# Waits for the weighted values placed ahead of the transposes, and the first group's queries laid out by ScalarE

### What does this kernel compute?

```python
def _L0_conv_ref(x, wq, bq, wk, bk, wv, bv, wo, bo):
    q = x @ wq.T + bq ; k = x @ wk.T + bk ; v = x @ wv.T + bv
    ...
    k_unf = _unfold(k) ; v_unf = _unfold(v)          # 49 shifted copies
    logits = jnp.einsum('ndhw,ndkhw->nkhw', q, k_unf) * scale
    attn = jax.nn.softmax(logits, axis=1)
    out = jnp.einsum('nkhw,ndkhw->ndhw', attn, v_unf)
    ...
    return out @ wo.T + bo

x = x + _L0_conv_ref(_ln_c(x), ...)
t = t + _L0_ffn_ref(_ln_t(t), ...)                   # 8 experts, the top 2 of each token
```

### Which lines change?

TensorE's waits for `turned_probabilities_kept`, `heads_low` and `v_rows_loaded` of the weighted values stand ahead of the transposes of the same step, instead of between the transposes and the weighted values. Group 0 of `q_bd` is written by ScalarE straight out of PSUM, with one instruction for each head whose scale and bias are zero for the channels of other heads; group 1 still goes by `q_sb` and GpSimd, now in step 1 instead of step 2. `q_bd` has three buffers instead of two, and the counts of the semaphores follow. Two small tables (`own_scale`, `own_bias`) are made once at the start.

```diff
-        q_bd = sb("q_bd", [P, 2, G, NT, HG, QQ])
+        q_bd = sb("q_bd", [P, 3, G, NT, HG, QQ])
+        own_scale = sb("own_scale", [P, HG])
+        own_bias = sb("own_bias", [P, G, HG])
...
         @block.tensor
...
-                            for count in due(q_spread, j.lin(G, G)):
+                            for count in due(q_spread, j.lin(1, 1)):
...
-                                    qs = q_bd[:, j.parity, g, 2 * pair + t].rearrange("p h q -> p (h q)")
+                                    qs = q_bd[:, j.c % 3, g, 2 * pair + t].rearrange("p h q -> p (h q)")
...
                         for count in due(turned_probabilities_kept, b.lin(BATS, kb - 1)):
                             pe.wait_ge(turned_probabilities_kept, count)
+                    w, kw = lag(j, k, 4)
+                    if w.inside:
+                        for count in due(turned_probabilities_kept, w.lin(BATS, kw + 1)):
+                            pe.wait_ge(turned_probabilities_kept, count)
+                        for count in due(heads_low, w.lin(BATS, kw - 1)):
+                            pe.wait_ge(heads_low, count)
+                        if kw % G == 0:
+                            loads = (NB + 1) * (w.c // NB) + w.c % NB + 3
+                            for count in due(v_rows_loaded[kw // G], 16 * ROWS * loads):
+                                pe.wait_ge(v_rows_loaded[kw // G], count)
+                    if b.inside:
                         for u in range(UNITS[kb // G]):
                             mm = pe.transpose(ps_t[kb % 2][0:KK, u, :], s_sb[:, kb, u, :], id_sb[:, :])
                         mm.then_inc(probabilities_turned, 1)
 
                     b, kb = lag(j, k, 4)
                     if b.inside:
-                        for count in due(turned_probabilities_kept, b.lin(BATS, kb + 1)):
-                            pe.wait_ge(turned_probabilities_kept, count)
-                        for count in due(heads_low, b.lin(BATS, kb - 1)):
-                            pe.wait_ge(heads_low, count)
-                        if kb % G == 0:
-                            loads = (NB + 1) * (b.c // NB) + b.c % NB + 3
-                            for count in due(v_rows_loaded[kb // G], 16 * ROWS * loads):
-                                pe.wait_ge(v_rows_loaded[kb // G], count)
...
+                dve.tensor_scalar(own_scale[:], own_sb[:], SCALE, None, ALU.mult).then_inc(mask_cast, 1)
+                dve.wait_ge(mask_cast, 2)
+                for g in range(G):
+                    dve.tensor_scalar(own_bias[:, g], own_sb[:], bq_sb[:, g:g + 1], None, ALU.mult).then_inc(mask_cast, 1)
...
         @block.scalar
...
-                        for count in due(q_spread, j.lin(G, G)):
+                        for count in due(q_spread, j.lin(1, 1)):
                             act.wait_ge(q_spread, count)
-                        for g in range(G):
+                        for count in due(scores_made, j.lin(BATS)):
+                            act.wait_ge(scores_made, count)
+                        for g in range(1):
+                            for hh in range(HG):
+                                mm = act.activation(q_bd[:, n2.c % 3, g, :, hh, :], ps_qk[:, g].rearrange("p (t q) -> p t q", t=NT),
+                                                    ACT.Identity, bias=own_bias[:, g, hh:hh + 1], scale=own_scale[:, hh:hh + 1])
+                        for g in range(1, G):
                             mm = act.activation(q_sb[:, n2.parity, g], ps_qk[:, g], ACT.Identity, bias=bq_sb[:, g:g + 1], scale=SCALE)
                         mm.then_inc(q_kept, 1)
...
         @block.gpsimd
...
-                    if k in (1, 2) and n1.inside:
-                        g = k - 1
+                    if k == 1 and n1.inside:
+                        g = 1
...
-                        for count in due(scores_made, j.lin(BATS), pool):
+                        for count in due(scores_made, j.lin(BATS, -BATS), pool):
                             pool.wait_ge(scores_made, count)
                         pool.tensor_tensor(
-                            q_bd[:, n1.parity, g],
+                            q_bd[:, n1.c % 3, g],
```

More of the change, by code:

```diff
@@ L306, in build @@
         q_kept = sem("q_kept", NBANDS)
-        q_spread = sem("q_spread", G * NBANDS)
+        q_spread = sem("q_spread", NBANDS)
         v_made = sem("v_made", NBANDS)
@@ L433, in load_tables @@
                 sp.dma_start(low_in[:], lower).then_inc(weights_loaded, 16)
-                sp.dma_start(own_sb[:], own).then_inc(weights_loaded, 16)
             n_vz = 16 * 4
@@ L475, in body @@
                     sp.dma_start(id_sb[:], ident).then_inc(projections_loaded, 16)
+                    sp.dma_start(own_sb[:], own).then_inc(projections_loaded, 16)
                     for dst, src in ((bq_sb, bq), (bk_sb, bk)):
@@ L584, in _ @@
         def _(pe):
-            for count in due(projections_loaded, 16 * 8):
+            for count in due(projections_loaded, 16 * 9):
                 pe.wait_ge(projections_loaded, count)
@@ L622, in body @@
                         if j.c == 0 and k == 0:
-                            for count in due(weights_loaded, 16 * 12):
+                            for count in due(weights_loaded, 16 * 11):
                                 pe.wait_ge(weights_loaded, count)
                             pe.wait_ge(projection_weights_low, 5)
-                            pe.wait_ge(mask_cast, 3)
+                            pe.wait_ge(mask_cast, 6)
                         for count in due(exponentials_made, j.lin(BATS, k - 1)):
@@ L1141, in _ @@
                 act.copy((wq, wk_, wv, wo)[n][0][:], w_raw[:, n]).then_inc(projection_weights_high, 1)
-            act.wait_ge(mask_cast, 1)
+            act.wait_ge(mask_cast, 4)
             def body(j):
@@ L1298, in body @@
                         pool.tensor_tensor(rs2[0:HT, :], ve2[0:HT, :], half_sb[0:HT, :], ALU.pow).then_inc(ln2_scale, 1)
-                    if k in (1, 2) and n1.inside:
-                        g = k - 1
+                    if k == 1 and n1.inside:
+                        g = 1
                         if n1.c == 0:
-                            for count in due(weights_loaded, 16 * 12, pool):
+                            for count in due(weights_loaded, 16 * 11, pool):
                                 pool.wait_ge(weights_loaded, count)
```

### What does the profiler show before the change?

One profiled execution on the slowest core, in us unless ns is written; L12 is line 12 of the kernel. 1 busy time (PEld: TensorE's weight loads), 2 busy tenths in 40 slices (PEclk: granted clock), 3 DMA queues, 4 the chain that ended last, 5 costly groups with the idle time before them and its releaser, 6 DMA issues.

```text
span 1793.8 us, 74789 instructions
## 1 busy us (share of the span) xinstructions
PE 1691.6 (94%) x28080; PEld 1514.2 (84%) x28080; DVE 1268.4 (71%) x4245; ACT 1014.1 (57%) x3494; POOL 1217.1 (68%) x1170
## 2 busy tenths in 40 slices
PE   5999999999999999999999973999999999999995
PEld 5788888888888888888888763999999999999994
DVE  4577767777776777777777758777777777777773
ACT  3555555555555555555555534666556666555663
POOL 2477777777777777777777764666666666666664
PEclk9999999999999999999999976999999999999998
DMA  4543344343434334343433325777777777777773
GB/s 119 167 120 114 107 113 126 106 121 103 114 106 131 107 106 121 104 121 113 116 106 110 103 77 204 171 176 171 169 171 169 171 174 174 172 169 171 169 174 59
DMA packets 178143, 241.89 MB, mean 135 GB/s; under 512 B 25644, under 2 KB 142908, under 8 KB 177516
## 3 DMA queue, kind: packets, MB, share of 16 engines
q1 hardware_dynamic: 136380, 181.74, 34.6%
q0 software_dynamic: 41408, 55.37, 18.1%
HBM read 155.19 MB, written 84.34 MB: 134 GB/s over the span
## 4 chain that ended last, share of the span: by engine, by line
PE 71%; POOL 10%; issue 9%; DVE 6%; DMA 2%; SPq 0%; ACT 0%; DVEq 0%; POOLq 0%; ACTq 0%
PE pf_h L775 17%; PE pf_y L802 16%; PE ps_s L642 8%; PE ps_qk L594 5%; PE ps_o L670 5%; PE ps_t L653 4%; POOL q_bd L1308 4%; PE ps_vy L747 3%; POOL s_sb L1289 3%; PE ps_vy L707 3%; PE ps_qk L601 3%; PE pf_x L788 2%; PE ps_vy L731 2%; DMA out<-f_y,f_id 2%; PE ps_s L629 2%
## 5 line engine op out<-in xcount | busy, mean ns | idle before, releaser
L1367 POOL DMA_INDIRECT out<-f_y,f_id x212 | 368.0, 1736 | 248.3 <-ACT f_y L1266 201.1
L1289 POOL TENSOR_TENSOR s_sb<-s_sb,rs 128x360 f32<-128x360 f32 x336 | 221.4, 659 | 221.3 <-DVE rs L1017 218.9
L1161 ACT ACTIVATE s_sb<-ps_s,mx 128x120 f32<-128x120 f32 x784 | 276.4, 362 | 87.2 <-DVE mx L1005 87.2
L1325 POOL DMA_INDIRECT slots<-xn,pos x224 | 220.2, 983 | 58.0 <-issue 53.5
L775 PE MATMUL pf_h<-f_xh,f_wh 128*128 128x256 f32 x848 | 250.5, 295 | 2.6 <-DVE f_wl L1094 2.6
L802 PE MATMUL pf_y<-w_hi,f_hh 128*128 x848 | 245.6, 290 | 1.5 <-DVE f_t L1129 1.5
L1094 DVE TENSOR_TENSOR f_wl<-f_w,f_wh 128x1024 fp32r<-128x1024 f32 x106 | 129.9, 1225 | 165.2 <-ACT f_wh L1235 165.2
L1266 ACT ACTIVATE f_y<-f_t,f_cw 128x256 f32<-128x256 f32 x212 | 96.5, 502 | 263.5 <-DVE f_t L1129 263.5
L642 PE MATMUL ps_s<-k_pad,q_bd 128*64 128x70 f32 (+2 forms) x5152 | 244.9, 235 | 0.0
L775 PE MATMUL pf_h<-f_xh,f_wl 128*128 128x256 f32 x848 | 240.5, 284 | 0.0
L775 PE MATMUL pf_h<-f_xl,f_wh 128*128 128x256 f32 x848 | 240.4, 284 | 0.0
(11 more groups left out here) (143 smaller groups left out, 4572.6 us busy)
## 6 DMA issues: line engine op xcount, KB each, us to landing
f_w<-in_W SPq DMA_DIRECT2D x106, 512.0 KB, 4.4
f_x<-slots SPq DMA_DIRECT2D x106, 272.0 KB, 2.8
v_win<-v_pad SPq DMA_DIRECT2D x488, 40.0 KB
v_win<-v_pad SPq DMA_DIRECT2D x244, 60.0 KB
x_in<-in_x SPq DMA_DIRECT2D x56, 224.0 KB, 3.4
v_pad<-v_sb SPq DMA_DIRECT2D x224, 56.0 KB
x_res<-in_x SPq DMA_DIRECT2D x56, 224.0 KB, 2.8
out<-x_sb SPq DMA_DIRECT2D x56, 224.0 KB, 3.2
```

What stands on the lines that cost most here:

```text
L1161: mm = act.activation(s_sb[:, kb, t, :], ps_s[kb % 2][:, t], ACT.Exp, bias=mx[:, kb, t:t + 1], accum_out=sm[:, kb, t:t + 1])
L1289: pool.tensor_tensor(s_sb[:, kb, 0:n, :], s_sb[:, kb, 0:n, :], rs[:, kb, 0:n].unsqueeze(2).broadcast_to([P, n, KK]), ALU.mult).then_inc(pr ...
L1325: pool.indirect_dma_start(slots, bass.IndirectOffsetOnAxis(ap=pos[0:HT, o.parity, 2 * h + i:2 * h + i + 1], axis=0), xn2[0:HT, o.parity, h ...
L1367: pool.indirect_dma_start(out, bass.IndirectOffsetOnAxis(ap=f_id[:, i.slot(4), h, :], axis=0), f_y[:, i.slot(4), h, :], None, compute_op=A ...
```

### How fast was the old version?

| what | value |
|---|---|
| time, median of 3 runs | 1793.94 us (1793.2 to 1798.0) |
| profiled execution: its own time | 1795.6 us |
| profiled execution: span | 1793.8 us |
| mean granted TensorE clock | 0.977 |
| busy: PE | 1691.6 us (94%) |
| busy: PEld | 1514.2 us (84%) |
| busy: DVE | 1268.4 us (71%) |
| busy: ACT | 1014.1 us (57%) |
| busy: POOL | 1217.1 us (68%) |
| POOL L1308, spreading the queries | 188.2 us in 112 instructions |

### What was predicted before the run?

The prediction took TensorE to bound the attention stage (busy 18.49 of 18.60 us of a band). Its sum was 1793.9 + 10 us for the holes, nothing for the queries, about 1804 us, with a range of 1778 to 1815 us.

### Did it help?

The kernel now needs 1.1% more time.

The change made the kernel slower: 1813.96 us (median of 4 runs, 1810.42 to 1815.42) against 1793.57 us for the kernel before on the same chip, a ratio of 1.0107 with a 95% interval of 1.009 to 1.0123. That is 20.4 us. The profiled execution took 1814.87 us with a span of 1813.1 us.

The account below looks back on a forecast made before the run.

Parts of the forecast that it names:

- That TensorE is the limit, and that only holes in its stream count: Attention stage: TensorE busy 18.49 of 18.60 us a band; only shortening its stream or putting a hole in it counts.
- the 0.17 us ahead of the weighted values: Idle time of the weight loads behind the transposes, taken as a matter of narrower tiles; no gain expected.
- 0.41 less 0.14: Second step of a band: new hole less lateness already there, some 0.27 us, up to 15 us by 56 bands, taken as 10.
- the prediction's half: VectorE's arrival already late behind the transposes in about half of the bands, by 0.14 us a band on average.
- I count nothing: Queries: ScalarE's longer layout keeps 0.7 us of slack, GpSimd loses a 1.68 us spread a band; 0 us for either.
- the main term: The new hole ahead of the transposes in the second step of a band, taken as 10 us in all.

### Why was the prediction right in its direction and half in its size?

The main cause of the measured loss is one of the three moved waits, that for VectorE's low part of the heads (the instruction that frees an output buffer for the weighted values), in the second and third of the six steps of a band. Between 200 and 1000 us the trace after shows TensorE idle for 29.8 us ahead of the transposes of the probabilities, where the one before shows 0.0; first the line before, then the one after:

```profile
L653 PE MATMUL ps_t<-id_sb,s_sb 128*120 128x128 f32 x610 | 122.9, 295 | 0.0
```

```profile
L666 PE MATMUL ps_t<-id_sb,s_sb 128*120 128x128 f32 x599 | 118.5, 291 | 29.8 <-DVE oT_lo L1033 25.5 <-issue 2.5
```

With that wait put back in these two steps alone, and everything else as in the change, the kernel took 1784.21 us instead of 1813.96; with it moved in the second step alone, in the kernel before, it took 1809.08 us instead of 1791.71.

**That TensorE is the limit, and that only holes in its stream count: right.** Its work did not change (1695 against 1692 us busy), and the time follows the holes: a band took 18.75 us after and 18.43 us before, as means of 41 and 42 bands of the traces, and the difference times 56 bands is 18 of the 20.4 us. The granted clock has no part in it: it was 1.00 between 200 and 1000 us in both traces.

**That the 0.17 us ahead of the weighted values is not the price of the waits between: right.** After the change no wait stands there, and the timeline shows 0.17 us as before. With all waits ahead except that for VectorE in the second and third steps, the kernel was not faster than with the change of the queries alone (1784.21 and 1784.28 us), where gains of 0.1 us in the 224 steps left without a wait between would have given 22 us. A like gap stands ahead of the score loads behind the mask product (0.24 us in the first step), where there never was a wait; both are places where the weight tile becomes narrower (120 columns to 32, and 128 to 64). The Trainium skill states in "TensorEngine Tiling (Array Packing)", section "Key Properties", that a change of the tiling mode drains TensorE. The trace agrees in one direction only: it has 0.17 and 0.24 us at these two places, but on the way back from 32 columns to 128 (weighted values, then query projection) the loads follow within 0.03 us. What the gap is was not varied by a run.

**That the moved wait makes a hole in the second step: right; its size, 0.41 less 0.14, some 0.27 us in bands like the one shown "and less in others", taken as 10 us in all: mis-sized.** The prediction took it that behind the 0.4 us of transposes VectorE is late in about half of the bands. It was late in all: in each of 42 bands before, the weighted values start 0.15 us behind VectorE's end. In the band of the prediction VectorE ends at 510.91, and the loads behind the transposes idle for 0.32 us instead of 0.17, which the profile calls "issue" and does not put down to VectorE:

```profile
511.02 0.38 PEld L670 LDWEIGHTS ps_o<-pT,v_win 120*32 120x32 f32 x32 [0.32 <-issue]
511.05 0.45 PE L670 MATMUL ps_o<-pT,v_win 120*32 120x16 f32 x32
```

So the 16 waits for VectorE that the profile lists within 600 us (some 32 bands), on which the prediction's half rested, are not all of the late bands. With the wait ahead of them the transposes cover nothing, and their own time, 0.34 us from their start to that of the weighted values, is added in every band. In the prediction's terms, as means: the transposes start 0.64 us later and not 0.41, as VectorE ends 0.49 us behind their old start and another 0.15 us passes from its end to theirs, which the prediction left out; and 0.30 us comes back ahead of the weighted values, not 0.14. Some 0.33 us a band stays, by 56 bands 18 us. The kernel before with this one wait moved in this one step measured 17.4 us more, where the prediction took 10.

**The third step was not looked at: a missing term.** In the band of the prediction VectorE's low part ends there at 513.69, 0.14 us ahead of the transposes:

```profile
513.49 0.20 DVE L1024 TENSOR_TENSOR oT_lo<-ps_o,oT_hi 128x64 fp32r<-128x64 f32 x1
...
513.83 0.43 PE L653 MATMUL ps_t<-id_sb,s_sb 128*120 128x128 f32 x2
```

Set end against start alone, the moved wait looks free there. But after the change the transposes of this step start 0.26 us behind VectorE's end as a mean of 41 bands, so they come 0.21 us later, and 0.03 us comes back: 0.18 us a band, 10 us. With the wait for VectorE put back in the second step alone the kernel still took 1793.48 us, and with it back in the third as well 1784.21 us.

**"I count nothing" for the queries, neither for ScalarE's longer layout nor for the spread that GpSimd loses: right for ScalarE, wrong for the change of the queries as a whole.** ScalarE's five instructions end at 506.13, 0.9 us ahead of the key projection (507.07), about as forecast (0.7 us). But with the new queries and the waits in their old place the kernel was 7.4 us faster. By the profile the spread that GpSimd lost stood on TensorE's way, two hops off: GpSimd's power for the normalisation, VectorE's scaling of the tokens, TensorE's transposes of them. In 800 us TensorE waited 6.7 us there before and 0.7 us with the new queries alone. That chain is read from the waits and was not varied by itself. The prediction asked who keeps TensorE waiting, and did not ask who keeps that one waiting.

**The three terms do not add up by themselves.** The waits alone cost 23.1 us, the queries alone win 7.4 us, and both together cost 20.4 us: by the medians all but about 3 of the 7.4 us are lost (23.1 less 20.4), and the intervals are too wide to say it closer. The bands of the traces agree, with 18.80 us as a mean for the waits alone and 18.75 us for both. With the waits alone, the interval from the output projection to the transposes of the tokens is already 1.57 us instead of 1.74, so the new queries find nothing left to shorten there. The hole of the second step does not do that: with it alone the interval is still 1.74 us. The only other interval that differs by more than 0.04 us between these two kernels is that of the third step, so it is most likely the hole there that delays TensorE until VectorE is ready; it was not tried alone in the kernel before. So the two missing terms (10 us more, 7 us less) nearly cancelled, and the range held the time, by 1 us at its upper end of 1815 us, although the main term was 10 us where 17.4 were measured. That the range held is in part luck.

**Left open.** In the second step the weighted values start 0.15 us behind VectorE's end with two waits between (for the transposed probabilities and for VectorE), and 0.05 us behind it with that for VectorE alone. By 56 bands the 0.10 us are 5.6 us, which the medians do not show (1784.28 against 1784.21 us); the two profiled executions differ that way (1787.26 and 1783.19 us), within the spread of the runs. And in the third step the transposes' loads begin 0.23 us after VectorE's end, not 0.12 us as in the second; the next wait in line there, that for the windows of the values, is not made in the second step at all, and whether it adds the rest was not tried alone.

### What carries over to other kernels?

A wait moved ahead of independent work takes away that work as cover; before moving one, set the time at which its producer ends against the new place, step by step and not in one step only, and add the time from the producer's end to the start of the one that waits (0.15 us in the second step here, 0.26 us in the third). Where the engine already starts right behind that producer's end, the wait is late today, whatever the list of waits calls it. Satisfied waits between two groups of matmuls showed no cost here (0.17 us of gap with and without), so a constant gap on the weight-load row should first be looked for at a place where the same gap stands without any wait. An engine taken off work may help two hops further on, and what that gains can be lost again where a new hole delays the engine that would have used it.

### What did the runs show of the hardware?

Identical gaps of 0.17 us ahead of the loads of 32-column weights behind the transposes stood with two or three waits between and with none. From the end of VectorE's instruction to the start of the TensorE instruction that waited for it, 0.05 us passed with that wait alone, 0.15 us with another wait ahead of it, and 0.26 us in the third step, where a further wait follows it. ScalarE's layout of one head, written in runs of 16 elements with a scale read from a table, took 0.55 us on average (four ended 1.83 us after the first began), against 0.48 us for 128x224 values written in one run with a constant scale; which of the two differences costs was not varied. These are the means of the two groups in the trace after:

```profile
L1191 ACT ACTIVATE q_bd<-ps_qk,own_bias,own_scale 128x224 f32<-128x224 f32 x172 | 78.8, 552 | 0.2 <-PE ps_qk L596 0.2
...
L1194 ACT ACTIVATE q_sb<-ps_qk,bq_sb 128x224 f32<-128x224 f32 x43 | 20.6, 479 | 0.0
```
